# Two attention and expert layers on one core: values one key tile at a time, spreads multiplied from PSUM, top-8 routing, and an order of the seams to match

## The chip, the cores and the metric

The kernel runs on one core of a Trainium2 chip (trn2). The metric is the device time of one execution in microseconds (us). The core's engines work side by side, each through its own list of instructions in order, and wait for one another through semaphores: PE (TensorE) multiplies into the eight banks of PSUM, DVE (VectorE) and ACT (ScalarE) read those banks and work elementwise, POOL (GpSimd) does small work beside them, and SP's queue issues most transfers.

## What is computed

The input x has 2 sequences of 256 tokens with 128 features, the context 2 sequences of 512 keys. Four blocks follow one another, each added to its input.

```python
x = x + _L0_xattn_ref(_layernorm(x), ctx, ctx, mask, ...)   # 16 heads of 8, masked softmax
x = x + _L0_ffn_ref(_layernorm(x), ...)    # 16 experts of 96, top 4 in the best 2 of 4 groups, + shared expert
x = x + _L1_xattn_ref(_layernorm(x), ctx, ctx, ...)         # has a norm of its own (ln_g, ln_b) inside, no mask
x = x + _L1_ffn_ref(_layernorm(x), ...)    # 8 experts of 256 with a norm inside, top 2, norm at the end
# routing of L0: w = scores of the chosen experts / their sum * 2.5
# hact = silu(g) * u * combine[:, :, None];  y = einsum('nei,ehi->nh', hact, w2) + shared
```

In layer 1, x is normed twice before the queries are made: `_layernorm(x)`, then `_layer_norm(q, ln_g, ln_b)`.

## The kernel before, in words

The four blocks are written out by hand for each engine, in the order in which that engine is to run them; nothing is scheduled by a program. The sequences are called b = 0 and 1, the layers l = 0 and 1, and a head of both sequences together n (0 to 31 in a layer).

**Attention** runs in steps s = 0 to 40 (`attention`, L581 on PE, L1051 on DVE, L1321 on ACT), a head for each step, in a pipeline. In step s, PE multiplies the scores of head s by rows (`score_rows`, L351: two matmuls of 512 columns, banks 0 and 1), DVE takes their maximum (`head_max`: L819 in layer 0, where the mask's bias is added, L822 in layer 1), POOL splits two heads' maxima into three bf16 parts (L1517 to L1520), PE transposes these (`max_transpose`, L368, in odd steps) and ACT copies them into the stack of queries (`max_copy`, L1280). Five steps behind, PE multiplies the scores of head s-5 by columns, less the maximum (`score_cols`: L395 adds the mask's bias in layer 0, L399; four key tiles of 128, in two halves), and ACT takes their exponential (L1295). From step 9 on PE multiplies the probabilities of four heads at a time by the values (`values`, L422): four heads lie side by side in 32 columns of the array each, and the four key tiles are added up in bank 6. Before the change two key tiles are multiplied in every odd step, 8 matmuls in the program, each two passes (16 entries) in the trace. ACT then copies bank 6 (`o_copy`, L1302), PE transposes it (`o_transpose`, L432) and DVE divides (`divide`, L832 and L834). Steps 32 to 40 have no new rows, and the last step with columns is 36.

**Seam work** hangs on the steps: each engine has a list of (step, function). For sequence 0 these are the transposition of the attention (`att_transpose`, L439), the output projection (L446), its addition and the norm (`add_attention`, L850; `normalise`, L772), the transposed tokens (L326, L786), the router's logits (L456), their exponential (L1315), and the routing on DVE (`route0`, parts 0 to 3; `route1`). On DVE a step of s-0.5 stands between the two maxima of step s. All of it uses bank 7 (`MISC`), one user at a time (`misc_free`).

**Routing** finds an expert's rank by comparing each value with each other (`ranks`, L861 to L869, with a table `tie` that breaks ties): 16 x 16 comparisons for each token in part 2 of `route0`, 4 x 4 in part 1, 8 x 8 in `route1`.

**Experts of layer 0** are in 7 units for each sequence, six of two 128-row tiles and a seventh, the shared expert. A unit is `up0` on PE (L510, L511: f32, 256 columns, two passes each), `silu` on ACT (L1353), `hidden0` on DVE (L971: times the second product, from PSUM; L973: times the combine weights), and `down0` on PE (L527, added up in bank 6). The combine weights are spread over the rows of a tile by a matmul with a selection matrix (`spread0`, L487, bank 7), which ACT copies to SBUF (`c_evacuate`, L1339). For sequence 0 the products of `up0` rotate through three pairs of banks, for sequence 1 through two. The norms before the queries of layer 1 are two passes on DVE (`normalise("a1")`, `norm_stats("a1n")`, `normalise("a1n")`), with two roots on POOL. The query parts go through DRAM and back (`q_out`, `q_in`), which rearranges them by head, in one transfer for 16 heads in layer 1.

**Experts of layer 1** (L547 to L577 on PE, L994 and L1005 on DVE, L1383 on ACT) are changed by their routing alone.

At the start the transposed mask is loaded on SP's queue behind the first eight heads' keys and queries (L1653), and DVE turns it into a bias in step 2 (`column_bias`, L1102).

## Time and profile before

| | us |
|---|---|
| median of 2 runs | 282.66 (282.05 to 283.28) |
| the profiled execution's own time | 282.63 |
| its span, first to last instruction | 281.1 |
| PE busy | 235.9 (84%) |
| DVE busy | 198.8 (71%) |
| ACT busy | 158.0 (56%) |
| POOL busy | 80.3 (29%) |

Busy is the union of an engine's instructions; since matmuls overlap in their ends, PE's figure is not its share of its peak. The span is what the views show; 1.5 us of the execution lie outside it. The mean granted clock of PE is 0.957 of full speed.

### The profile page before, as it was taken

What the parts mean: (1) busy time and instruction counts of PE and PEld (TensorE: products, weight loads), DVE (VectorE), ACT (ScalarE), POOL (GpSimd) and SP (SyncE); (2) the same over time, 40 slices, a digit from 0 to 9 for tenths busy, and PEclk for the clock granted to TensorE, in tenths of its full rate; (3) what the DMA queues carried; (4) which work ended last, traced back from release to release, by engine and by line L of the source; (5) the groups of instructions that cost most, each with busy time, mean ns of one, the idle gap of its engine ahead of it and who ended that gap; (6) DMA issues with size and microseconds to landing.
All of it is one profiled execution on the core that took longest, in us unless ns stands there. A gap on an engine that the chain in (4) does not pass through costs nothing.

```text
span 281.1 us, 5133 instructions
## 1 busy us (share of the span) xinstructions
PE 235.9 (84%) x1650; PEld 142.4 (51%) x1662; DVE 198.8 (71%) x605; ACT 158.0 (56%) x224; POOL 80.3 (29%) x228
## 2 busy tenths in 40 slices
PE   3798899999868978888897789999998899789860
PEld 2463445554434656666576334444444456558560
DVE  7848957776666554797766984877777648899934
ACT  6592987667636722542332453777767746746640
POOL 4551432665121000100300341444413203523501
PEclk9999999999999996999999955999999999999997
DMA  7589699301100286000042660500000000000000
...
DMA packets 18059, 20.54 MB, mean 73 GB/s; under 512 B 1449, under 2 KB 15633, under 8 KB 17561
## 3 DMA queue, kind: packets, MB, share of 16 engines
...
q8 instruction: 13, 0.21, 0.3%
...
## 4 chain that ended last, share of the span: by engine, by line
PE 46%; DVE 28%; issue 8%; ACT 7%; DMA 5%; POOL 3%; SPq 1%; DVEq 1%; POOLq 0%; ACTq 0%
PE bank L422 10%; PE bank L351 8%; PE bank L399 6%; DVE row_max L822 4%; DVE st L994 3%; PE bank L527 3%; PE bank L395 3%; PE bank L510 3%; ACT probs L1295 3%; DMA probs<-in_maskT 3%; DVE shared_area L1024 2%; PE bank L511 2%; PE bank L577 2%; DVE early L1005 2%; PE bank L368 2%
## 5 line engine op out<-in xcount | busy, mean ns | idle before, releaser
L1295 ACT ACTIVATE probs<-bank 128x1024 f32<-128x1024 f32 x64 | 65.3, 1024 | 29.9 <-PE bank L399 25.0
L819 DVE CUSTOM_DVE_ANT_0 discard<-bank,bias_q 128x512 bf16<-128x512 f32 x64 | 42.5, 691 | 21.1 <-PE bank L351 18.9
L351 PE MATMUL bank<-k_stack,q_stack 72*128 72x512 bf16 x128 | 51.2, 402 | 4.8 <-DVE row_max L822 1.8
L399 PE MATMUL bank<-q_stack,k_stack 102*128 102x256 bf16 x256 | 50.8, 283 | 1.2 <-ACT q_stack L1280 0.5
L822 DVE TENSOR_REDUCE row_max<-bank 128x1 f32<-128x512 f32 x64 | 40.8, 683 | 12.2 <-PE bank L351 11.6
L422 PE MATMUL bank<-probs,v_ext 128*32 128x256 f32 x512 | 35.1, 392 | 1.4 <-ACT o_sb L1302 1.0
L399 PEld LDWEIGHTS bank<-q_stack,k_stack 102*128 102x128 bf16 x256 | 25.2, 102 | 19.6 <-issue 3.6
L1517 POOL CAST max_part<-row_max 128x4 bf16<-128x4 f32 x32 | 6.2, 194 | 85.1 <-DVE row_max L822 50.5
L1280 ACT COPY q_stack<-bank 6x512 bf16<-6x512 bf16 x32 | 18.5, 578 | 20.1 <-PE bank L368 19.7
L351 PEld LDWEIGHTS bank<-k_stack,q_stack 72*128 72x128 bf16 x128 | 12.6, 99 | 25.1 <-DVE row_max L822 11.2
L1383 ACT ACTIVATE early<-bank,col 128x256 f32<-128x256 f32 x32 | 15.4, 563 | 13.2 <-PE bank L562 13.2
L395 PE MATMUL bank<-bias_k,idb 128*128 128x512 bf16 x54 | 20.5, 379 | 2.2 <-DVE bias_k L1102 1.3
L422 PEld LDWEIGHTS bank<-probs,v_ext 128*32 128x32 f32 x512 | 14.4, 110 | 14.0 <-issue 7.3
L577 PE MATMUL bank<-experts_w,early 128*128 128x128 f32 x128 | 16.0, 278 | 3.0 <-DVE shared_area L1024 2.9
L577 PEld LDWEIGHTS bank<-experts_w,early 128*128 128x128 f32 x128 | 15.1, 192 | 5.7 <-DVE shared_area L1024 4.3
L510 PE MATMUL bank<-xT_f,experts_w 128*128 128x256 f32 (+1 forms) x52 | 16.8, 405 | 0.0
L1339 ACT COPY early<-bank 128x512 f32<-128x512 f32 x12 | 7.0, 584 | 16.1 <-PE bank L487 16.1
L547 PE MATMUL bank<-experts_w,xT_one 128*128 128x512 f32 x32 | 15.5, 602 | 0.5 <-DVE early L1005 0.3
L527 PE MATMUL bank<-experts_w,early 128*128 128x128 f32 x96 | 14.5, 304 | 1.5 <-DVE early L973 1.4
L511 PE MATMUL bank<-xT_f,experts_w 128*128 128x256 f32 (+1 forms) x52 | 15.5, 379 | 0.0
L1353 ACT ACTIVATE early<-bank 128x512 f32<-128x512 f32 x12 | 7.2, 598 | 14.7 <-PE bank L511 14.4
L527 PEld LDWEIGHTS bank<-experts_w,early 128*128 128x128 f32 x96 | 13.5, 214 | 3.3 <-DVE early L973 2.2
...
## 6 DMA issues: line engine op xcount, KB each, us to landing
...
```

The source lines that it names most:

```text
L351: mm(bank[:, qt, :], q_stack[0:STACK, b, h, qt * 128:(qt + 1) * 128], k_stack[0:STACK, b, h, :], start=True, stop=True).then_inc(for_max, 1)
L395: mm(bank[:, at + kts[0] // 2, :], idb[:, :], bias_k[:, kts[0]:kts[0] + 2, :].rearrange("p t q -> p (t q)"), start=True, stop=False)
L399: last = mm(o, k_stack[:, b, h, kt * 128:(kt + 1) * 128], q_stack[:, b, h, :], start=(l == 1), stop=(l == 1 or kt == kts[-1]))
L422: last = mm(bank[VW * j:VW * (j + 1), OUT, 0:S], v_ext[l][:, b * KT + kt, h * (DK + 1):h * (DK + 1) + VW], probs[:, (g * HG + j) % (2 * HG ...
L510: mm(bank[0:m, at + j, 0:S], wg0_sb[:, t * 128:t * 128 + m], xT["f0"][b][:, :], start=True, stop=True)
L511: last = mm(bank[0:m, at + j, S:2 * S], wu0_sb[:, t * 128:t * 128 + m], xT["f0"][b][:, :], start=True, stop=True)
L527: last = mm(bank[:, OUT, t * D:(t + 1) * D], hid0[0:m, u % 2, j, t * 128:(t + 1) * 128], w, start=(i == 0 and j == 0 and t == 0), stop=sha ...
L577: last = mm(bank[:, OUT, (e * QT + t) * D:(e * QT + t + 1) * D], hid1[:, w % 2, 2 * e + half, t * 128:(t + 1) * 128], wd1_sb[:, 2 * (2 * i ...
L819: ins = dve.tensor_tensor_reduce(discard[:, qt, :], bank[:, qt, :], bias_q[:, qt, :], 1.0, LOWEST, ALU.add, ALU.max, o)
L822: ins = dve.tensor_reduce(o, bank[:, qt, :], AX.X, ALU.max)
L1280: act.copy(q_stack[MAX_ROW:ROWS_K, b, h:h + MG, :], bank[MAX_ROW:ROWS_K, MISC, 0:S // 2].bitcast(BF16).unsqueeze(1) .to_broadcast([ROWS_K ...
L1295: act.activation(probs[:, n % (2 * HG), :], bank[:, at:at + 2, :].rearrange("p a n -> p (a n)"), ACT.Exp, scale=SCALE).then_inc(exp_done, 1)
```

## The change

1. **Values by key tile.** `values(g, kt)` multiplies one key tile, 4 matmuls, in every step from 9 to 40, in place of two tiles in every odd step. Both halves of `score_cols` now stand together, before the second matmul of `score_rows`.
2. **Early second mask.** Its load stands behind the first mask's on SP's queue.
3. **Spreads multiplied from PSUM.** `weighed0` reads the spread weights in banks 0 and 1 in turn (the last in bank 7); ACT's copies are gone. `up0` rotates through two pairs of banks (2, 3 and 4, 5) for both sequences, and the shared expert's first unit uses bank 0.
4. **Shared expert first** for sequence 0 (it needs no routing), last for sequence 1.
5. **Top-8 routing.** `take` (DVE's MAX and MATCH_REPLACE) finds the largest two or four in place of `ranks`; the table of ties and its load and cast are gone.
6. **Two norms of layer 2 in one**: one pass with a root that holds both.
7. **Seam work at odd steps**, and new hand-written orders for the seam and the experts; the tables of both activation functions are loaded by hand around the second router exponential; the first four heads' queries of layer 1 come in a transfer of their own.

```diff
-            def values(g, pair):
+            def values(g, kt):
...
-                for kt in range(2 * pair, 2 * pair + 2):
-                    for j in range(HG):
+                for j in range(HG):
...
-                    if s >= PV_LAG and (s - PV_LAG) % 2 == 0:
-                        values(l * B * NG + (s - PV_LAG) // HG, (s - PV_LAG) % HG // 2)
+                    if s >= PV_LAG:
+                        values(l * B * NG + (s - PV_LAG) // HG, (s - PV_LAG) % HG)
...
+        SHARED = T0 // 2
+        UNITS = [[SHARED, *range(SHARED)], [*range(SHARED), SHARED]]
+        def up_bank(u):
+            return (2, 4)[u % 2] if u else 0
+        def spread_bank(b, i):
+            n = b * SHARED + i
+            return MISC if n == B * SHARED - 1 else n % 2
...
             def spread0(b, i):
...
+                if n >= 2:
+                    pe.wait_ge(hid0_ready, unit(*divmod(n - 2, SHARED)) + 1)
...
             def up0(b, i):
...
-                if before >= 0:
-                    pe.wait_ge(hid0_ready, before + 1)
+                if u >= 3:
+                    pe.wait_ge(hid0_ready, u - 1)
...
-            def ranks(values, e, beats_ge, beats_gt):
...
+            def take(chosen, n, values, width):
                 for t in range(QT):
+                    (then if t == QT - 1 else noted)(dve.max(r_top8[:, t, :], values[:, t, 0:width]))
+                then(copy(chosen[:, :, 0:n], r_top8[:, :, 0:n]))
                 for t in range(QT):
+                    (then if t == QT - 1 else noted)(dve.match_replace(r_left[:, t, 0:width], chosen[:, t, :],
+                                                                       values[:, t, 0:width], TAKEN))
...
+            def weighed0(b, i):
+                u = unit(b, i)
+                dve.wait_ge(c_spread, b * SHARED + i + 1)
+                c = spread_bank(b, i)
+                tt(hid0[:, u % 2], gated[:, u % 2], bank[:, c, :].rearrange("p (j s) -> p j s", j=2), ALU.mult)\
+                    .then_inc(hid0_ready, 1)
...
-            normalise("a1", 0, res[2][0])
-            norm_stats("a1n", 0, norm["a1"][0])
             hidden0(1, 1)
-            normalise("a1n", 0, norm["a1"][0])
+            normalise("a1n", 0, res[2][0])
...
+                if n == "a1n":
+                    then(pool.tensor_scalar(var_eps[:, :], mean_var[n, b][:, :, 1], 1.0 + EPS, EPS * EPS, ALU.mult, ALU.add))
...
             silu(0, 2)
+            load_table(6, ACT.Exp)
+            gate_exponential(0, 1)
+            load_table(2, ACT.Silu)
             silu(0, 3)
...
-            q_in(2, every, q_stacked[2])
+            q_in(2, slice(0, HG), heads_stacked[0])
+            q_in(2, slice(HG, H), q_stacked[2])
```

On DVE the seam of layer 0 moves from 29, 29.5, 30.5, 31, 31, 33.5, 34 and 39 (add, normalise, copy, routing parts 0 to 3, with part 3 last) to 29.5, 30.5, 31.5, 34, 34, 36 and 36; on PE the output projection from 28 to 29, the tokens from 30 to 31, the logits from 31 to 33. On PE, `keep_busy(1, 6)` (six matmuls of 512 columns for nobody) stands ahead of the second transposition of the combine weights.

PE's instructions in two steps in the middle of layer 0's attention. L351 is a half of the rows, L395 and L399 the columns, L368 the maxima, L422 the values. Before, an odd step and the start of the next:

```order
L351 MATMUL bank<-k_stack,q_stack 128x512
L395 MATMUL bank<-bias_k,idb 128x512
L399 MATMUL bank<-q_stack,k_stack 128x256 x2
L351 MATMUL bank<-k_stack,q_stack 128x512
L368 MATMUL bank<-idb,max_part 128x128 x2
L395 MATMUL bank<-bias_k,idb 128x512
L399 MATMUL bank<-q_stack,k_stack 128x256 x2
L422 MATMUL bank<-probs,v_ext 32x256 x8
L351 MATMUL bank<-k_stack,q_stack 128x512
```

After, the end of an odd step and an even step (L364 are the rows, L408 and L412 the columns, L444 the transposed outputs, L434 the values):

```order
L434 MATMUL bank<-probs,v_ext 32x256 x4
L364 MATMUL bank<-k_stack,q_stack 128x512
L408 MATMUL bank<-bias_k,idb 128x512
L412 MATMUL bank<-q_stack,k_stack 128x256 x2
L408 MATMUL bank<-bias_k,idb 128x512
L412 MATMUL bank<-q_stack,k_stack 128x256 x2
L364 MATMUL bank<-k_stack,q_stack 128x512
L444 MATMUL bank<-idf,o_sb 128x128 x2
L434 MATMUL bank<-probs,v_ext 32x256 x4
```

The block of 8 has become two blocks of 4, one for each step, and the columns stand in one piece.

DVE's instructions in the routing of sequence 1, among the experts. L971 and L973 are a unit's two multiplications, L861 to L869 are `ranks`. Before:

```order
L861 TENSOR_TENSOR bias_q<-r_biased 128x512
L862 TENSOR_TENSOR bias_q<-r_biased 128x512
L864 TENSOR_TENSOR bias_q<-bias_q,tie 128x256 x2
L867 TENSOR_TENSOR bias_q<-bias_q 128x256 x2
L869 TENSOR_REDUCE r_rank<-bias_q 128x32
L971 TENSOR_TENSOR early<-early,bank 128x512
L973 TENSOR_TENSOR early<-early 128x512
```

After, with L994 and L1001 for a unit's two multiplications:

```order
L994 TENSOR_TENSOR early<-early,bank 128x512
L1001 TENSOR_TENSOR early<-early,bank 128x512
L885 MAX bias_q<-r_biased 128x8 x2
L886 COPY bias_q<-bias_q 128x2x4
L888 MATCH_REPLACE bias_q<-bias_q,r_biased 128x16 x2
L929 SCALAR_TENSOR_TENSOR combine<-bias_q,r_score 128x32
```

Seven instructions over 256 or 512 elements have become five over 16 or fewer, and they stand behind the last unit that needs no weights of sequence 1. The second multiplication of a unit now reads a bank.

PE's instructions behind the last block of values of layer 0's attention. L487 is a spread, L466 the transposed combine weights, L527 a `down0`. Before:

```order
L432 MATMUL bank<-idf,o_sb 128x128 x2
L510 MATMUL bank<-xT_f,experts_w 128x256
L511 MATMUL bank<-xT_f,experts_w 128x256
L510 MATMUL bank<-xT_f,experts_w 128x256
L511 MATMUL bank<-xT_f,experts_w 128x256
L466 MATMUL bank<-idb,c_part 48x128 x2
L487 MATMUL bank<-c_rows,sel 128x256 x4
L439 MATMUL bank<-idf,att 128x128 x2
L487 MATMUL bank<-c_rows,sel 128x256 x2
L527 MATMUL bank<-experts_w,early 128x128 x4
L446 MATMUL bank<-aw,attT 128x128 x2
```

After (L480 the weights, L531 and L532 an `up0`, L508 a spread, L550 a `down0`):

```order
L480 MATMUL bank<-idb,c_part 48x128 x2
L444 MATMUL bank<-idf,o_sb 128x128 x2
L531 MATMUL bank<-xT_f,experts_w 128x256
L532 MATMUL bank<-xT_f,experts_w 128x256
L531 MATMUL bank<-xT_f,experts_w 128x256
L532 MATMUL bank<-xT_f,experts_w 128x256
L508 MATMUL bank<-c_rows,sel 128x256 x2
L451 MATMUL bank<-idf,att 128x128 x2
L550 MATMUL bank<-wsd_sb,early 128x128 x2
L508 MATMUL bank<-c_rows,sel 128x256 x2
L458 MATMUL bank<-aw,attT 128x128 x2
```

The combine weights are wanted two units of `up0` earlier, and the shared expert's `down0` stands where PE waited for a spread.

## Rows read from the trace of the kernel before

**Rows 1.** The page: granted clock in 40 slices of 7 us, in tenths of full speed.

```profile
PEclk9999999999999996999999955999999999999997
```

**Rows 2.** The chain in order of time, whole span: start us, us, what.

```profile
40.01 1.00 PE bank L422 x16
...
72.89 1.00 PE bank L422 x16
...
89.86 1.07 PE bank L422 x16
...
98.09 1.00 PE bank L422 x16
...
145.52 1.78 PE bank L527 x16
...
153.83 0.89 PE bank L527 x8
...
175.97 1.00 PE bank L422 x16
...
205.56 1.00 PE bank L422 x16
```

**Rows 3.** Timeline of PE around one block of values, layer 0.

```profile
47.74 0.38 PE L399 MATMUL bank<-q_stack,k_stack 102*128 102x256 bf16 x2
48.05 1.07 PE L422 MATMUL bank<-probs,v_ext 128*32 128x256 f32 x16
49.05 0.39 PE L351 MATMUL bank<-k_stack,q_stack 72*128 72x512 bf16 x1
49.28 0.38 PE L395 MATMUL bank<-bias_k,idb 128*128 128x512 bf16 x1
```

**Rows 4.** Timeline of DVE in layer 1, behind a block of values at 187.0.

```profile
188.43 1.29 DVE L822 TENSOR_REDUCE row_max<-bank 128x1 f32<-128x512 f32 x2 [1.04 <-PE bank L351]
```

**Rows 5.** Timeline of DVE at the start: the bias waits for the mask.

```profile
24.82 0.69 DVE L1102 TENSOR_SCALAR bias_k<-probs 128x1024 bf16<-128x1024 int32 x1 [0.47 <-DMA probs<-in_maskT]
```

**Rows 6.** PE's waits, 40 to 92 us: us in total, times, longest.

```profile
PE bank L368 <- DVEq L851: 1.3, 1, 1.3
```

**Rows 7.** Timeline of PE in an `up0`.

```profile
148.53 0.59 PE L510 MATMUL bank<-xT_f,experts_w 128*128 128x256 f32 x2
148.96 0.59 PE L511 MATMUL bank<-xT_f,experts_w 128*128 128x256 f32 x2
```

**Rows 8.** Groups of instructions, 99 to 155.6 us: busy us, mean ns, idle before.

```profile
L973 DVE TENSOR_TENSOR early<-early 128x512 f32<-128x512 f32 x12 | 8.3, 692 | 0.9 <-ACT early L1339 0.5
...
L971 DVE TENSOR_TENSOR early<-early,bank 128x512 f32<-128x512 f32 x12 | 8.2, 681 | 5.9 <-ACT early L1353 3.9 <-PE bank L527 1.1 <-DVE xT_f L786 0.3
```

**Rows 9.** The chain in the second routing: 16 x 16 comparisons.

```profile
123.28 0.60 DVE bias_q L861
...
125.57 0.70 DVE r_rank L869
```

**Rows 10.** Timeline of DVE in the same routing: two of the 4 x 4 comparisons.

```profile
119.89 0.19 DVE L861 TENSOR_TENSOR bias_q<-r_gsum 128x32 bf16<-128x32 f32 x1
120.00 0.18 DVE L862 TENSOR_TENSOR bias_q<-r_gsum 128x32 bf16<-128x32 f32 x1
```

**Rows 11.** PE's waits, 99 to 155.6 us: us in total, times, longest.

```profile
PE bank L487 <- ACTq L1341: 1.9, 2, 1.1
PE bank L351 <- issue: 1.5, 1, 1.5
```

**Rows 12.** Timeline of ACT around the second router exponential.

```profile
115.94 1.28 ACT L1315 ACT_TABLE_LOAD   x1
117.23 0.20 ACT L1315 ACTIVATE r_exp<-bank 128x32 f32<-128x32 f32 x1
```

**Rows 13.** Windows: us, PE, PEld, DVE, ACT, POOL busy (x), granted clock, DMA share, GB/s.

```profile
161.50:169.50 8.00, 7.03 (x27) 3.04 (x25) 6.90 (x17) 3.92 (x5) 3.51 (x12) 0.50 0.54 171
169.50:175.20 5.70, 5.70 (x29) 2.48 (x28) 2.31 (x5) 2.35 (x3) 0.80 (x4) 0.51 0.01 3
```

375 lines of the change are left out of this document (178 added, 197 removed).

## The prediction

> **What bounds the kernel now.** I read the page first: PE is busy 84% of the span and DVE 71%, and the granted clock is full but for a dip in slice 16 and a longer one in slices 24 and 25 [rows 1]. So I read the chain in order of time, with the blocks of values as milestones, since PE runs one in every second step [rows 2]. It cuts the span into stages. Layer 0's attention: 16 steps in 72.89 - 40.01 = 32.9 us, 2.05 a step; then 8 steps with the seam in 17.0 us to 89.86, then 9.2 us to the end of the last block at 99.1. Layer 0's experts: 99.1 to about 155.6, just behind the last `down0` of a two-tile unit at 153.83, 56.5 us. The start of layer 1's attention: 155.6 to 175.97, 20.4 us. Its 16 steady steps: 205.56 - 175.97 = 29.6 us, 1.85 a step. The rest is 75.5 us.
>
> For each stage I asked what waits. In layer 0's steady steps PE waits for nearly nothing: a pair of steps holds 4 halves of rows and 4 biases (512 columns, 49.28 - 49.05 = 0.23 each), 8 column matmuls (0.11), a block of values (1.09, below), 0.11 for a transposed maximum and 0.11 for half a transposed output, 4.0 us of the 4.1 [rows 3]. In layer 1 there is no bias, so PE has only 3.1 us of work in the 3.70 of a pair. There DVE starves while PE is in a block of values: behind the block of 187.0, DVE's next maximum had waited 1.04 us when it began at 188.43 [rows 4]. Afterwards PE waits for DVE in its turn.
>
> **The change, part by part.** The sum is made against the profiled execution's own 282.6 us (span 281.1, and 1.5 outside, which nothing here touches); the median of the runs is the same 282.7.
>
> *Values by key tile, layer 0.* Entering and leaving a block costs something. Two column matmuls begin at 47.74 and want 0.22, but the block begins at 48.05: 0.09 lost. It lasts 1.00 to the next matmul at 49.05, for four rounds of four heads at about 0.22, 0.88: 0.12 lost [rows 3]. Twice as many blocks thus cost 0.21 a pair where PE is the bound: steps 9 to 24, 8 pairs, **+1.8**. If only one crossing counts it is +0.8, if layer 1 pays too and gains nothing, +3.5.
>
> [...]
>
> *Values by key tile, layer 1.* PE's pair becomes 3.1 + 0.2 = 3.3. DVE's pair is four maxima at 1.29/2 = 0.65 [rows 4] and half a division (0.3), 2.9, so PE is late next, with small stalls: I take 3.35. (3.70 - 3.35) x 8 = **-2.8**. Bounds: -3.2 (3.3) and 0 (DVE still starves for as long in all).
>
> *Early second mask.* DVE idles 0.47 for it at 24.82 [rows 5]; also the second half of the rows of step 3 no longer stands behind the bias. **-0.7**. Cover: the keys' trip to DRAM now shares the queue with 0.5 MB of mask, but its reader is held by SP's other issues for over a microsecond. If that cover fails, +2 instead.
>
> *Seams of layer 0, steps 25 to 32.* 17.0 us for 8 steps from 72.89. PE's longest wait in it is 1.3 [rows 6], for a user of bank 7 whose DVE reader stands behind a maximum; two more are of the same kind. At odd steps a whole step lies between writer and next user. I walked both lists: the wait for the division goes, 0.4 stays at the transposed output of step 30 and about 0.7 at the tokens: **-2.1**. Steps 33 to 40: four more blocks cost 0.4 to 0.8, a single-tile `up0` saves itself for later: **+0.3**.
>
> *Experts of layer 0, 56.5 us.* PE's work: two entries of `up0` take 148.96 - 148.53 = 0.43 [rows 7], eight 1.73; `down0` is 8 entries of 1.78/16 = 0.11 [rows 2], 0.9; a spread as two column matmuls, 0.22; so 2.85 x 12, and 2 x 1.3 for the shared expert, 1.8 for eight halves of rows and 3 for the rest, 42. DVE's multiplications are 12 x 1.37 [rows 8]. What goes:
> the ranks of sequence 1: 123.28 to 126.27, 3.0, for 16 x 16 [rows 9], and the seven small instructions for 4 x 4, against two `take`s of five. MAX and MATCH_REPLACE are not in the trace. A small DVE instruction starts 0.11 behind one it needn't wait for, and takes 0.18 [rows 10], the reduction in rows 9 takes 0.70; five in a `take` give 0.6 to 3.0. I take 0.9, by the small ones, as they have 16 elements or fewer. For 16 x 16 that saves 2.1, for 4 x 4 some 0.2, and 0.3 are multiplications left out: 2.6; bounds 0 and 3.2.
> Sequence 0's routing ends before PE has done its first units instead of at 101; spreads no longer wait for ACT (PE waited 1.9 in two of them) [rows 11]; together about 4.
> The double norm: normalise, two statistics, a root on POOL, 1.9.
> The wait for layer 1's queries at 151, 1.5 [rows 11]: the first four heads' transfer is a quarter, and DVE reaches it earlier.
> Against that: six matmuls of `keep_busy` (1.3); two pairs of banks instead of three for sequence 0; and weights of sequence 1 that come behind the last free unit, where PE waits about 2. The multiplication from PSUM costs what it did: 681 ns with a bank, 692 without [rows 8]. Walking both lists unit by unit gives 48 us with every start on time; I allow two more: 50, **-6.5**. Bounds: -9 and -2 (only the two waits of rows 11 go, less 1.4 of `keep_busy`). ACT's copies are worth nothing but by these waits: ACT is busy 56% of the span.
>
> On ACT, each table load takes 1.28 us, and the exponential starts 0.01 after it [rows 12]. Both loads were there before; now they stand in a row with the exponential, the first ahead of its wait, the second ahead of `silu(0, 3)`. The Trainium skill (ScalarE: Activation LUTs, What ACT_TABLE_LOAD costs) adds a drain of 1.38 us to each switch, 2.66 in all. By that rule `silu(0, 3)` would come 1.4 later with PE waiting for its `down0`, and the total 1.4 more. Rows 12 show no such drain.
>
> *Start of layer 1's attention, 20.4 us.* 7 steps at 1.6 and 1.5 for the rows ahead are 12.7; the rest is seam of sequence 1 and a clock at half speed, 14 us from 161.5 to 175.2 [rows 13]. While PE was the bound there (169.5 to 175.2) that cost 2.9. The norm saves 1.9. If the clock dips again the stage is 18.4, if not 15.5: **-3.0**, nearer the first case, since the steps before the dip look much the same.
>
> *Rest.* Steps 27 to 40 of layer 1: fewer stalls at seams, one block more a pair: **-0.6**. Its 8 x 8 ranks, less than the 3.0 of the 16 x 16, twice, become `take`s: **-0.3**, most of it beside PE.
>
> Sum: +1.8 - 2.8 - 0.7 - 2.1 + 0.3 - 6.5 - 3.0 - 0.6 - 0.3 = -13.9. 282.6 - 13.9 = 268.7, say **269**; its own range 265 to 273.
>
> **The rivals.**
> *The split costs and gives nothing.* For it: the gaps of rows 3. Against: DVE's wait of 1.04 right behind a block. Layer 1's -2.8 falls away and a little is lost: 272.5.
> *The clock decides.* It dipped among the experts (slice 16) and for 14 us in layer 1 [rows 1, 13]. Without dips, 265.5; with a longer one in either stage, 272 to 274. By the Trainium skill (TensorE: Matmul & The Clock Gate, What's actually happening) the throttled state is the default and activity releases it, which the trace fits in so far as the first dip follows a stretch of PE's waits; fewer waits then speak for the fast case.
> *The experts keep their pace.* Chains of weights, multiplication and `down0` bind, not the work removed: the stage gives 2, and the seams 1: 275. For it: DVE is idle for 5.9 us before L971, waiting for others [rows 8]. Against: two of these others are removed.
> *Slower: two pairs of banks bind.* A product may start only when the unit two before is weighed, and the spread's bank hangs on the same event. If DVE's order makes that one before, a unit costs 1.73 + 0.3 + 0.6 + 1.4 + 0.9 = 4.9 us instead of 2.85. At 2.1 a unit the gain of 13.9 is gone from the seventh serial unit on; all twelve give 294. Against: the old kernel lived with two pairs in sequence 1, and units from 141.7 on ran at PE's pace.
> *The early mask delays the first heads.* +2.7 against my term: 271.5.
>
> **How the numbers follow.** My forecast 0.55; the split 0.1, the clock 0.15, the experts 0.12, the mask 0.04, the banks 0.04. The forecast's own 265 to 273 holds the first two and most of the clock's case. To leave out no more than 2 in 10 I go to 263 (every term near its better bound) and up to 277 (the experts' rival and one more). A measurement of this kernel can tell about 2% from no change, 277.0 to 288.3. The experts' rival together with the split's or the clock's is there: within 2% 0.09. Slower needs the banks: 0.03. Faster 0.88.
>
> **What would show each step.** The blocks of values of the steady steps 2.15 us apart in layer 0 (2.05 before) and 1.68 in layer 1 (1.85). The first exponential 0.7 earlier. Steps 25 to 32 in 15 us. The experts in 50 us, no wait for queries before the rows of layer 1, and a `take` of 0.9 us. The start of layer 1's attention in 15.5 or 18.4, by the clock. I am wrong if layer 1's pace stays at 1.85, if the experts take over 54 us, or if PE waits at `up0` for the unit two before.

## The result, and the profile after

The changed kernel takes 278.42 us (median of 11 runs, 277.76 to 280.36), the kernel before 283.28 beside it (10 runs, 282.05 to 287.46): a ratio of 0.983, 95% interval 0.979 to 0.987. It is 4.9 us faster where some 14 were forecast, and the time lies outside the forecast's range of 265 to 273. Here and below the ratios and their intervals leave out slow executions, those over 1.5% above the fastest of their kernel, while medians and ranges hold all of them.

Page of the changed kernel, span, engines and clock, which answers to [rows 1]:

```profile
span 276.0 us, 5099 instructions
PE 239.4 (87%) x1657; PEld 140.6 (51%) x1670; DVE 191.7 (69%) x590; ACT 150.7 (55%) x213; POOL 77.4 (28%) x223
PEclk9999999999999999999999655999999999999997
```

DVE's and ACT's work has shrunk as meant, and the dip of slice 16 is gone. The long dip has grown from two slices to three, and starts sooner.

To see where the time went I cut the span by the blocks of values, as the forecast did, but put the boundary of layer 1's steady part at step 13 instead of 11, since the clock of before is full again by then. Windows of the changed kernel (us, then busy time of PE, PEld, DVE, ACT and POOL with counts, granted clock, DMA share, GB/s):

```profile
35.28:68.89 33.61, 33.08 (x276) 16.13 (x279) 23.40 (x71) 23.95 (x30) 15.57 (x42) 1.00 0.45 122
68.89:87.09 18.20, 17.14 (x143) 8.76 (x145) 11.76 (x39) 11.49 (x15) 5.21 (x19) 1.00 0.07 23
87.09:96.36 9.27, 8.88 (x95) 4.41 (x94) 6.17 (x46) 6.51 (x9) 0.00 (x0) 1.00 0.18 40
96.36:147.93 51.57, 45.94 (x269) 35.22 (x263) 33.13 (x99) 12.52 (x21) 3.11 (x8) 1.00 0.28 63
147.93:174.90 26.97, 23.89 (x113) 10.04 (x112) 18.30 (x37) 11.55 (x16) 6.40 (x25) 0.62 0.49 162
174.90:198.26 23.36, 23.36 (x221) 11.76 (x219) 19.77 (x37) 18.41 (x24) 10.24 (x35) 1.00 0.01 2
198.26:221.97 23.71, 19.89 (x188) 9.44 (x186) 14.33 (x51) 16.14 (x23) 5.01 (x18) 1.00 0.00 1
221.97:276.00 54.03, 39.81 (x252) 29.21 (x244) 38.65 (x150) 25.71 (x52) 16.19 (x36) 0.97 0.02 6
```

Against before, with the forecast's term (its -2.8 for eight pairs of layer 1 is -2.45 for seven, and -0.35 goes to the stage ahead):

| stage | before | after | change | forecast |
|---|---|---|---|---|
| start to the values of step 9 | 35.32 | 35.28 | 0.0 | -0.7 |
| layer 0, steps 9 to 25 | 32.91 | 33.61 | +0.7 | +1.8 |
| steps 25 to 33 | 21.64 | 18.20 | -3.4 | -2.1 |
| step 33 to the last values | 8.85 | 9.27 | +0.4 | +0.3 |
| experts of layer 0, to the shared `down0` | 56.65 | 51.57 | -5.1 | -6.5 |
| shared `down0` to step 13 of layer 1 | 24.14 | 26.97 | **+2.8** | -3.35 |
| layer 1, steps 13 to 27 | 25.98 | 23.36 | -2.6 | -2.45 |
| step 27 to the last values | 21.25 | 23.71 | **+2.5** | -0.6 |
| the rest | 54.37 | 54.03 | -0.3 | -0.3 |

Two stages hold most of the miss. The first, from the shared `down0` to step 13 of layer 1, runs three quarters of its time at half the clock:

```profile
150.00:153.20 3.20, 1.76 (x11) 0.84 (x11) 3.08 (x11) 0.50 (x2) 1.70 (x6) 1.00 0.94 387
153.20:173.70 20.50, 18.93 (x84) 7.83 (x84) 12.48 (x22) 10.31 (x12) 4.50 (x18) 0.50 0.46 145
```

PE was busy for 1.76 of the 3.20 us ahead of the fall, waiting for a DVE that was busy for 3.08. The stretch at half the clock lasts 20.5 us, and 13.65 in [rows 13]. In the second stage, from step 27 on, PE is busy for 19.89 us where it was busy for 19.02 before, and waits for the rest. Timeline around layer 1's step 29 (start, us, engine, line; at the end the idle time before and its releaser):

```profile
203.20 0.68 PE L458 MATMUL bank<-aw,shared_area 128*128 128x128 f32 x4 [0.23 <-ACTq L1318]
203.72 0.38 PE L364 MATMUL bank<-k_stack,q_stack 72*128 72x512 bf16 x1
...
204.74 0.41 DVE L876 TENSOR_TENSOR res<-bank,res_bias 128x256 f32<-128x256 f32 x1
205.36 0.41 PE L444 MATMUL bank<-idf,o_sb 128*128 128x128 f32 x2 [0.61 <-DVEq L877]
```

The output projection (L458) of step 29 fills bank 7 at 203.2; its reader on DVE (L876) stands behind the maximum of the next step's first half, so it reads at 204.74; and step 30's transposed output (L444), which needs the bank, waits. The forecast had put a whole step between writer and next user of bank 7 by the odd steps. `o_transpose`, which comes in each fourth step, 30 among them, uses that bank too: in layer 0's seam the forecast left 0.4 us for it, in layer 1's term nothing.

The duration of `take` itself was forecast right. The one of 16 experts on DVE:

```profile
119.33 0.25 DVE L885 MAX8 bias_q<-r_biased 128x8 f32<-128x16 f32 x2
119.61 0.17 DVE L886 COPY bias_q<-bias_q 128x8 f32<-128x8 f32 x1
119.82 0.09 DVE L888 MATCH_VALUE_LOAD bias_q<-bias_q,r_biased 128x8 f32 x1
119.90 0.16 DVE L888 MATCH_REPLACE8 bias_q<-bias_q,r_biased 128x16 f32<-128x16 f32 x1
119.98 0.08 DVE L888 MATCH_VALUE_LOAD bias_q<-bias_q,r_biased 128x8 f32 x1
120.04 0.16 DVE L888 MATCH_REPLACE8 bias_q<-bias_q,r_biased 128x16 f32<-128x16 f32 x1
```

From 119.33 to 120.20, 0.87 us, against the forecast's 0.9.

### The profile page after: what moved, and what is told of

The parts are those of the page before. It is cut to its first block, busy times and chain, and to the rows that moved or that the text cites. A ratio compares the mean times of both kernels' runs of the same rounds, so it can differ in the third digit from the quotient of the medians.

```text
span 276.0 us, 5099 instructions
## 1 busy us (share of the span) xinstructions
PE 239.4 (87%) x1657; PEld 140.6 (51%) x1670; DVE 191.7 (69%) x590; ACT 150.7 (55%) x213; POOL 77.4 (28%) x223
## 4 chain that ended last, share of the span: by engine, by line
PE 65%; DVE 16%; issue 7%; ACT 5%; POOL 3%; DMA 2%; DVEq 0%; POOLq 0%; SPq 0%; ACTq 0%
PE bank L434 11%; PE bank L364 11%; PE bank L412 10%; PE bank L531 4%; PE bank L408 4%; PE bank L550 4%; PE bank L532 4%; PE bank L370 3%; PE bank L600 3%; DVE row_max L848 3%; DVE st L1030 2%; PE bank L570 2%; DMA x_sb<-in_x 2%; PE bank L444 1%; PE bank L381 1%
## 5 line engine op out<-in xcount | busy, mean ns | idle before, releaser
L1329 ACT ACTIVATE probs<-bank 128x1024 f32<-128x1024 f32 x64 | 64.4, 1023 | 14.7 <-PE bank L412 9.2
L845 DVE CUSTOM_DVE_ANT_0 discard<-bank,bias_q 128x512 bf16<-128x512 f32 x64 | 43.3, 690 | 19.8 <-PE bank L364 18.8
L364 PE MATMUL bank<-k_stack,q_stack 72*128 72x512 bf16 x128 | 51.7, 411 | 4.2 <-DVE row_max L848 2.7
L848 DVE TENSOR_REDUCE row_max<-bank 128x1 f32<-128x512 f32 x64 | 42.4, 687 | 14.9 <-PE bank L364 11.6
L412 PE MATMUL bank<-q_stack,k_stack 102*128 102x256 bf16 x256 | 46.9, 288 | 1.3 <-ACT q_stack L1314 0.4
L434 PE MATMUL bank<-probs,v_ext 128*32 128x256 f32 x512 | 41.8, 405 | 1.1 <-ACT o_sb L1336 1.1
L412 PEld LDWEIGHTS bank<-q_stack,k_stack 102*128 102x128 bf16 x256 | 26.2, 103 | 18.7 <-issue 3.8
L364 PEld LDWEIGHTS bank<-k_stack,q_stack 72*128 72x128 bf16 x128 | 12.7, 100 | 28.8 <-issue 12.4
L408 PE MATMUL bank<-bias_k,idb 128*128 128x512 bf16 x54 | 20.5, 380 | 0.0
L600 PE MATMUL bank<-experts_w,early 128*128 128x128 f32 x128 | 16.0, 278 | 2.9 <-DVE shared_area L1060 2.0
L600 PEld LDWEIGHTS bank<-experts_w,early 128*128 128x128 f32 x128 | 15.1, 192 | 5.7 <-DVE shared_area L1060 4.2
L434 PEld LDWEIGHTS bank<-probs,v_ext 128*32 128x32 f32 x512 | 10.8, 110 | 13.6 <-issue 8.8
L531 PE MATMUL bank<-xT_f,experts_w 128*128 128x256 f32 (+1 forms) x52 | 16.1, 391 | 0.0
L550 PE MATMUL bank<-experts_w,early 128*128 128x128 f32 x96 | 13.4, 282 | 2.8 <-DVE early L1001 2.8
L532 PE MATMUL bank<-xT_f,experts_w 128*128 128x256 f32 (+1 forms) x52 | 15.5, 379 | 0.0
L550 PEld LDWEIGHTS bank<-experts_w,early 128*128 128x128 f32 x96 | 12.0, 191 | 4.7 <-DVE early L1001 3.9
L1060 DVE SCALAR_TENSOR_TENSOR shared_area<-bank,combine,shared_area 128x128 f32<-128x128 f32 x32 | 9.7, 345 | 5.6 <-PE bank L600 5.0
```

Of the source, the lines that this page charges most:

```text
L364: mm(bank[:, qt, :], q_stack[0:STACK, b, h, qt * 128:(qt + 1) * 128], k_stack[0:STACK, b, h, :], start=True, stop=True).then_inc(for_max, 1)
L408: mm(bank[:, at + kts[0] // 2, :], idb[:, :], bias_k[:, kts[0]:kts[0] + 2, :].rearrange("p t q -> p (t q)"), start=True, stop=False)
L412: last = mm(o, k_stack[:, b, h, kt * 128:(kt + 1) * 128], q_stack[:, b, h, :], start=(l == 1), stop=(l == 1 or kt == kts[-1]))
L434: last = mm(bank[VW * j:VW * (j + 1), OUT, 0:S], v_ext[l][:, b * KT + kt, h * (DK + 1):h * (DK + 1) + VW], probs[:, (g * HG + j) % (2 * HG ...
L531: mm(bank[0:m, at + j, 0:S], wg0_sb[:, t * 128:t * 128 + m], xT["f0"][b][:, :], start=True, stop=True)
L532: last = mm(bank[0:m, at + j, S:2 * S], wu0_sb[:, t * 128:t * 128 + m], xT["f0"][b][:, :], start=True, stop=True)
```

## The experiments

All stage lengths come from one profiled execution of each kernel, cut as above. Between steps 9 of layer 0 and the last values of layer 1, a stage that an edit doesn't touch repeats to 0.02 us while the clock is full, so an edit's effect is read from its own stage, and the clock's apart from it. The exception is steps 13 to 27 of the kernel before, which lie between 25.96 and 26.13 us in its variants. In brackets stands how long the clock was at half in the stage. before_seam, pairs_l0_order, seam_out28 and mask_late ran once each, so their whole time says little. All times in us.

| kernel | 9-25 | 25-33 | 33-last | experts | to step 13 | 13-27 | 27-last | whole, median |
|---|---|---|---|---|---|---|---|---|
| before | 32.91 | 21.64 | 8.85 | 56.65 (6.8) | 24.14 (13.7) | 25.98 | 21.25 | 283.3 |
| after | 33.61 | 18.20 | 9.27 | 51.57 | 26.97 (20.5) | 23.36 | 23.71 | 278.4 |
| fill_l1 | 33.62 | 18.20 | 9.27 | 53.17 (3.4) | 20.93 | 23.36 | 24.74 (3.4) | 275.3 |
| seam_l1_old | 33.61 | 18.19 | 9.27 | 53.23 (3.4) | 23.96 (13.7) | 23.37 | 21.79 | 278.7 |
| pairs_l0 | 32.03 | 18.06 | 9.11 | 53.22 (3.4) | 23.97 (13.7) | 23.37 | 23.70 | 274.9 |
| before_split | 33.87 | 20.45 | 9.43 | 55.63 (3.4) | 27.36 (22.0) | 25.78 (5.3) | 21.75 | 284.2 |
| no_keep_busy | 33.62 | 18.20 | 9.27 | 51.96 (3.4) | 27.67 (21.4) | 26.06 (5.9) | 23.72 | 278.9 |
| order_seq1 | 33.62 | 18.20 | 9.27 | 51.28 (3.4) | 23.94 (13.7) | 23.36 | 23.71 | 275.7 |
| before_take | 32.92 | 21.64 | 8.85 | 55.43 (6.8) | 23.62 (10.2) | 26.13 | 21.24 | 282.6 |
| before_norm | 32.92 | 21.65 | 8.85 | 55.36 (3.4) | 21.36 (3.4) | 26.09 | 21.25 | 283.3 |
| before_fill | 32.90 | 23.11 (3.4) | 8.85 | 54.73 | 21.38 | 25.96 | 21.23 | 280.5 |
| before_seam | 32.91 | 18.91 | 9.31 | 55.68 (3.4) | 24.31 (13.7) | 26.05 | 21.24 | 283.9 |
| pairs_l0_order | 32.91 | 18.91 | 9.11 | 51.57 | 26.93 (20.5) | 23.36 | 23.71 | 277.7 |
| seam_out28 | 33.61 | 18.20 | 9.27 | 51.58 | 26.98 (20.5) | 23.36 | 22.49 | 278.1 |
| best3 | 32.03 | 18.06 | 9.12 | 49.12 | 20.71 | 23.37 | 20.89 | 264.9 |

**fill_l1: keep PE busy at the start of layer 1's attention.**

```diff
+ FILL = {4: (2, 3), 5: (2, 2), 6: (2, 2), 7: (1, 2), 8: (1, 2)}
  score_rows(n, 0)
+ if l == 1 and s in FILL: keep_busy(5 if s == 4 else OUT, FILL[s][0])
...
+ if l == 1 and s in FILL: keep_busy(5 if s == 4 else OUT, FILL[s][1])
```

> The changed kernel, with 3 to 5 matmuls that keep TensorE busy in each of steps 4 to 8 of layer 1's attention (they write a bank that nobody reads; 3 to 5 of some 0.22 us a step). Theory A (TensorE's waits for VectorE between 148 and 153 us are what the clock falls after): the granted clock stays full or nearly so between 153 and 174 us, where it was 0.50; the values blocks of steps 9 and 13 come 2 us and 6 us earlier, and the time is 278.4 - 5 to 6 = 272.5 to 273.5 us. Theory B (the fall comes from something else that the stage always has, such as the transfers of the second layer's weights at 390 GB/s from 150 us on): the clock falls near 153 us all the same, the added matmuls cost up to 0.4 us a step at half speed, and the time is 278.5 to 280.5 us.

Measured 275.26 us, ratio 0.975 (0.969 to 0.981). With these matmuls, called the filler below, the clock does not fall in this stage:

```profile
149.60:153.20 3.60, 3.52 (x19) 1.50 (x19) 3.51 (x9) 0.80 (x3) 0.99 (x5) 1.00 0.61 198
...
151.70:155.20 3.50, 3.33 (x20) 1.64 (x18) 3.39 (x10) 0.80 (x2) 1.69 (x6) 1.00 0.97 396
...
153.20:156.00 2.80, 2.63 (x18) 1.44 (x16) 2.71 (x7) 1.02 (x2) 1.30 (x5) 1.00 1.02 427
156.00:170.50 14.50, 12.66 (x97) 6.42 (x96) 11.94 (x22) 9.42 (x12) 4.11 (x16) 1.00 0.49 150
```

The stage takes 20.93 instead of 26.97 us. The stretch from 151.70 lies as far behind the shared `down0` as the one from 150.00 in the changed kernel: the transfers are as heavy (396 and 387 GB/s) and DVE is as busy, but PE is busy for 3.33 of 3.50 us, and the clock stays full there and at 427 GB/s behind it. So the transfers are not what it falls with; theory A. Step 13 came 6.0 us earlier after the shared `down0`, as A said; step 9 only 1.7. Part of the gain is given back by three falls of 3.4 us each in the profiled execution (276.60 us), near 128, 217 and 261 us, and the whole stays 1.8 us above A's range.

**seam_l1_old and seam_out28: layer 1's seam steps as before, all of them or the output projection's alone.**

```diff
-  (29, lambda: out_projection(1, 0)),
+  (28, lambda: out_projection(1, 0)),
-  (27.5, lambda: attT_copy(1, 0)), (29.5, lambda: add_attention(1, 0)),
+  (27, lambda: attT_copy(1, 0)), (28, lambda: add_attention(1, 0)),
```

> The changed kernel, with layer 1's seam steps (output projection, gate, routing, statistics, exponential) back where they stood before. Theory A (the new places lose the 2.5 us between step 27 and the last block of layer 1, since the output projection at step 29 is followed by its reader half a step later and the next user of bank 7 at step 30): step 27 to the last block takes 21.5 to 22.3 us instead of 23.7, and the time is 276.2 to 277.0 us. Theory B (the twelve more entries into and exits from a values block and the later up1 cost it): 23.5 us and 278.2 us, or more, since the old places want two steps without values.

> The changed kernel with only layer 1's output projection back at step 28 and VectorE's copy and addition around it back at 27 and 28. Theory A (bank 7 is the cause: at step 29 the projection's reader stands behind a maximum while the transposed output of step 30 waits for it): steps 27 to 33 in 12.0 us instead of 12.8, and 1.0 us or less of the rest's 10.9. Theory B (the gate, the routing and the statistics at 33.5 to 37 cost it): steps 27 to 33 as they were, 12.8 us, and 10.9 behind them.

From step 27 on, 21.79 and 22.49 us instead of 23.71. With the projection alone, steps 27 to 33 take 11.56 instead of 12.77, and the steps behind stay at 10.93:

```profile
198.25:209.81 11.56, 10.30 (x99) 5.46 (x98) 8.68 (x21) 8.42 (x12) 3.31 (x14) 1.00 0.01 1
209.81:220.74 10.93, 9.10 (x89) 4.12 (x90) 5.70 (x30) 7.61 (x12) 1.71 (x4) 1.00 0.00 0
```

So bank 7 cost 1.2 us, somewhat more than theory A had, and the later places of up1, gate, routing and statistics 1.2 more behind step 33 (10.94 to 9.78 with all of them back), while those between cost 0.5 when they go back (11.55 to 12.01). seam_l1_old as a whole takes 278.74 us, but its four runs lie between 274.3 us at a clock of 0.962, the profiled one, and 280.4 at 0.939, so that this says little on 1.9 us.

**pairs_l0 and before_split: the split undone in layer 0, and the split alone.**

```diff
-  if s >= PV_LAG: values(g, (s - PV_LAG) % HG)
+  whole = l == 0
+  if s >= PV_LAG and not (whole and (s - PV_LAG) % 2): values(g, range(kt, kt + 1 + whole))
```

> The changed kernel, with two key tiles per block of values again in layer 0 alone. Theory A (a block's entry and exit are paid where TensorE is the bound; the trace after shows 0.7 us more in steps 9 to 25): steps 9 to 25 in 32.9 us instead of 33.6, steps 25 to the last block 0 to 0.5 us shorter, and the time is 277.2 to 277.8 us. Theory B (in layer 0 too the shorter blocks shorten the waits of the seam, which gained 1.3 us more than forecast): steps 25 to 33 take 1 us more than 18.2, and the time is 278.6 to 279.4 us.

> The kernel before, with the values by key tile in both layers and nothing else changed. Theory A (the split alone makes layer 1's steady pace): layer 1's 16 steps in 26.7 us instead of 29.6 (1.67 a step), layer 0's 16 steps 0.7 us longer, in the seams 0.5 us lost: 280.9 us at 283.3 before. Theory B (the pace of layer 1 also hangs on the other changes): layer 1 at 1.75 or more a step, and 282.5 to 284 us.

pairs_l0: 274.87 us, ratio 0.973 (0.967 to 0.978). Steps 9 to 25 take 32.03 instead of 33.61: the split costs 1.58 there, for 8 more blocks 0.20 each, and 0.3 behind them. Theory A, but 0.9 better than before was, which neither theory had. (The whole fell by more than 1.9 since the clock's long fall was 13.7 us here.) before_split's clock was at half until 186.8 us, so its pace in layer 1 is read behind that: steps 17 to 27 take 16.73 us (190.55 to 207.28), 1.67 a step, what the changed kernel has. The split alone makes that pace, theory A; in layer 0's seam it also gave 1.2, where in the changed kernel it costs 0.1, and in steps 9 to 25 it costs 0.96, not 1.58. So what the split is worth in layer 0 hangs on the order around it. The whole shows no gain: 284.23 us, ratio 0.993 (0.985 to 1.001), with ten runs from 279.3 us at a clock of 0.970 to 288.6 at 0.928.

**pairs_l0_order and before_seam: what else made layer 0 faster.**

```diff
   score_cols(m, range(0, KT // 2))
-  score_cols(m, range(KT // 2, KT))
   score_rows(n, 1)
   max_transpose(...)
+  score_cols(m, range(KT // 2, KT))
```

> The changed kernel with two key tiles per block in layer 0 (pairs_l0), and in layer 0's steps the order of before too: first half of the column scores, second half of the rows, transposed maximum, second half of the column scores. Theory A (the order of the change, both halves of the columns ahead of the rows, is what makes pairs_l0 0.9 us faster than before in steps 9 to 25): 32.9 us in steps 9 to 25 again. Theory B (something else does, such as the mask loaded early): 32.0 us as in pairs_l0.

> The kernel before, with layer 0's seam work at the changed kernel's odd steps (output projection, tokens, gate, routing) and nothing else changed. Forecast: 2.1 us less in steps 25 to 33, 19.5 instead of 21.6 us. Theory A (the places alone make the whole gain of the seam): 18.1 to 18.7 us, as in the changed kernel with two key tiles per block. Theory B (the places give their 2.1 and the order within a step the rest): 19.3 to 19.8 us.

With the old order inside a step, steps 9 to 25 take 32.91 us and steps 25 to 33 18.91: to 0.01 us what before and before_seam have. So the seam's odd steps give 2.7 of the 21.64, and the order within a step 0.9 in each of the two stages, with two key tiles per block; with one it gives at most 0.3 in steps 9 to 25 (33.87 in before_split, 33.61 in the changed kernel). Theory A in the first. before_seam's 18.91 lies between its two theories: the places give more than their 2.1, and the order the rest. Its whole, 283.9 us, shows nothing of it, since step 9 came 3 us later there (38.27 us), with a fall of the clock at 27 us. What in the order makes the 0.9 is open. The one difference that shows all through the stage is the start of a block of values: 0.20 or 0.31 us behind the last column matmul's start in the old order, 0.15 behind the last transposed maximum's in the new one. A bias matmul starts 0.22 to 0.23 us after a row matmul in both, but for one gap of 1.0 in the old order.

**before_fill: before at the full clock in both stages.** It has four times three idle matmuls in the experts between 103 and 107 us, and the 19 of fill_l1 in layer 1's steps 4 to 8 (the expectation counts 17).

> The kernel before, with matmuls that keep TensorE busy where it waits in layer 0's experts between 103 and 107 us (four times three), and in steps 4 to 8 of layer 1's attention (17 in all), and nothing else changed. It shows both stages of before at the full clock. Theory A (the clock, not the work removed, made much of the experts' gain, and hid nothing at the start of layer 1): the experts take 54.0 to 55.0 us instead of 56.6, and the shared down0 to step 13 of layer 1 takes 21.0 to 21.5 us, against 20.9 for the changed kernel at the full clock, so that the change gains under 0.6 us there; 278 us in all. Theory B (the clock cost nothing in the experts, and at full clock the norm and the rest gain the 1.9 to 3 us of the forecast): 56 us or more for the experts, 22.8 to 24 us for the start of layer 1; 281 us in all.

```profile
100.17:154.90 54.73, 47.28 (x271) 34.59 (x265) 38.94 (x116) 18.91 (x32) 4.17 (x10) 1.00 0.27 59
154.90:176.28 21.38, 18.94 (x130) 9.12 (x131) 19.18 (x43) 11.66 (x17) 7.43 (x27) 1.00 0.52 176
```

Theory A in both stages; the whole, 280.45 us, lies between the theories, for the clock fell for 3.4 us in steps 25 to 33 and once more in the tail. The clock had cost before 1.9 us in the experts, so of the changed kernel's -5.1 there 3.2 are work and waits. And with the filler in both, the whole change gains 0.45 us at the start of layer 1 (21.38 to 20.93), not 3.35. That is a comparison of kernels with idle matmuls in them. Without, there is one at an equal fall: it begins 6 us behind the shared `down0` and lasts 13.7 us in before and in three variants of the changed kernel:

```profile
155.37:179.51 24.14, 21.24 (x113) 9.08 (x113) 19.34 (x43) 11.69 (x17) 7.51 (x27) 0.72 0.46 155
147.97:171.94 23.97, 20.83 (x112) 9.08 (x112) 18.26 (x37) 11.34 (x16) 6.40 (x25) 0.72 0.55 179
```

The first line is before's, the second pairs_l0's; seam_l1_old has 23.96 and order_seq1 23.94. That is 0.2 us less. What the change gives at the full clock without filler, no run shows.

**before_take and before_norm: two of the removals alone.** The routing by `take` and the one norm, each in the kernel before.

> The kernel before, with the routing by the eight largest (take) in place of the ranks and nothing else changed. The forecast's term: experts 2.6 us shorter, 54.0 instead of 56.6 us, and 0.3 in layer 1. Theory A (the ranks of 120 to 127 us stand on the path, VectorE being busy 9.3 of 10 us): 53.8 to 54.2 us, and 280.4 us in all at 283.3 before. Theory B (others wait as long: the products from 130.9 us on hang on units that TensorE is late with): 55.5 us or more, and 282 us or more in all.

> The kernel before, with layer 2's two norms in one and nothing else changed. The forecast's term: 1.9 us in the experts' stage and 1.9 in the start of layer 1's attention. Theory A (both on the path): experts 54.7 instead of 56.6 us, steps up to 9 of layer 1 1.9 us shorter, 279.5 us. Theory B (TensorE has units in store while VectorE norms): under 0.7 us in each, and 282 us or more in all, apart from the clock, whose fall may move.

before_take: 282.56 us, ratio 0.996 (0.9925 to 0.9999). DVE's busy time in the experts falls from 38.86 to 36.28 us, by the forecast's 2.6, and the stage by 1.2 at the same time at half the clock. before_norm: 283.33 us, 0.9935 (0.989 to 0.998). In the experts `take` alone lands at 55.43 and the norm at 55.36 us, against 55.63 in before_split and 55.68 in before_seam with as long a fall as before_norm's, so that the norm gives 0.3 there: both near theory B.

In the start of layer 1 it is otherwise. The whole stage takes 21.36 us in before_norm and 21.38 in before_fill, but before_norm has 3.4 us at half the clock in it. Cut at steps 9 and 11 (before_norm first, then before_fill):

```profile
154.37:166.29 11.92, 8.74 (x50) 3.71 (x50) 11.33 (x25) 6.06 (x10) 4.27 (x16) 1.00 0.78 265
166.29:172.12 5.83, 5.17 (x33) 2.31 (x33) 3.08 (x7) 2.63 (x4) 0.80 (x4) 0.71 0.00 0
```

```profile
154.90:168.42 13.52, 11.90 (x68) 5.75 (x68) 12.68 (x31) 6.15 (x10) 5.18 (x18) 1.00 0.68 234
168.42:172.68 4.26, 3.59 (x33) 1.85 (x33) 2.90 (x7) 2.63 (x4) 0.79 (x4) 1.00 0.00 0
```

With the clock full in both, before_norm is at step 9 1.6 us sooner; 0.3 of that is the filler's, by which before_fill's norm begins later. So the one norm gives 1.3 to 1.6 us here, near the forecast's 1.9 and theory A, and the fall that follows takes 1.6 back.

**no_keep_busy and order_seq1: the start of sequence 1's experts.** The first line is PE's and in both kernels, the rest DVE's and in order_seq1 alone.

```diff
-  keep_busy(1, 6)
   combine_transpose(0, 1)
...
+  gated0(1, 0)
   c_copy(0, 1)
   add_experts0(0)
-  hidden0(1, 0)
+  weighed0(1, 0)
```

Timeline of PE at that place in the changed kernel:

```profile
123.03 1.24 PE L370 MATMUL bank<-early,idb 128*128 128x512 bf16 x5
124.20 0.29 PE L480 MATMUL bank<-idb,c_part 128*48 128x128 bf16 x2
124.97 0.59 PE L508 MATMUL bank<-c_rows,sel 48*128 48x256 bf16 x4 [0.48 <-issue]
127.70 0.49 PE L550 MATMUL bank<-experts_w,early 128*128 128x128 f32 x2 [2.13 <-DVE early L1001]
```

And of DVE:

```profile
122.15 0.19 DVE L940 TENSOR_TENSOR c_part<-c_rest,c_part 128x32 bf16<-128x32 f32 x1
124.53 0.28 DVE L949 COPY c_rows<-bank 48x256 bf16<-48x256 bf16 x1 [2.19 <-PE bank L480]
125.06 0.49 DVE L1014 TENSOR_TENSOR res<-bank,res 128x128 f32<-128x128 f32 x2 [0.24 <-DVE c_rows L949]
```

The weights are ready at 122.34, and DVE has then stood for 2.2 us when it goes on at 124.53, since PE runs idle matmuls ahead of the transposes.

> The changed kernel without the six matmuls of keep_busy(1, 6) ahead of sequence 1's combine_transpose. Theory A (they stand on the path: the routing parts are ready at 122.3 us, up0 ends at 122.8, and the transposes that VectorE waits for begin only at 124.2 us): layer 0's experts take 1.2 us less, 50.4 instead of 51.6 us, if the clock is full there (1.6 us more with a short fall of 3.4 us, as three of the other runs have it near 128 us). Theory B (VectorE and the weights bind here, the six lie in a wait): 51.4 to 51.6 us. In all 277.2 or 278.4 us.

> The changed kernel without keep_busy(1, 6), and with VectorE's gated0(1, 0) ahead of c_copy(0, 1) and weighed0(1, 0) behind add_experts0(0), so that neither stands between the copied weights and the first product of sequence 1. Theory A (VectorE's order there costs what TensorE waited 2.1 us at 127.7 us for): down0(1, 0) comes 2.0 to 2.5 us earlier and the experts take 49.1 to 49.6 us. Theory B (VectorE has no slack behind it, and the next units give it back): 50.4 us, as without keep_busy alone. In all 276.1 or 277.2 us with the clock as it was.

no_keep_busy takes 278.89 us (276.89 to 283.67), 0.9815 (0.975 to 0.988). The experts take 51.96 and 51.28 us, each with 3.4 us at half the clock. Against pairs_l0 and seam_l1_old, which have the same fall (53.22), that is 1.3 and 1.9 less: theory A in the first, and 0.1 us short of A's range in the second, where the order gives 0.7 beside the 1.3. order_seq1: 275.66 us, 0.9735 (0.968 to 0.979).

**mask_late: the second mask loaded where it was.**

> The changed kernel with the second mask loaded where it was before, behind the first eight heads' transfers, and nothing else changed. Theory A (the early mask helps the first exponential and something behind takes it back): the first exponential 0.5 to 0.8 us later after the first maximum (6.8 instead of 6.0 us), and values of step 9 within 0.2 us of where they are, 14.7 us behind the first maximum. Theory B (the forecast: the gain stays): step 9 0.7 us later.

The values of step 9 come 15.82 us behind the first maximum instead of 14.66, 1.2 us later: theory B. But that is one execution, and with the late load the mask does not always land at the same time. DVE's bias in mask_late, and in before_split, which has the late load too:

```profile
25.61 0.69 DVE L1138 TENSOR_SCALAR bias_k<-probs 128x1024 bf16<-128x1024 int32 x1 [1.05 <-DMA probs<-in_maskT]
```

```profile
24.29 0.69 DVE L1101 TENSOR_SCALAR bias_k<-probs 128x1024 bf16<-128x1024 int32 x1
```

In the seven kernels with the late load DVE waited for it for 0, 0, 0.47, 0.55, 0.71, 1.05 and 1.67 us; in the thirteen with the early one never. So the early mask is worth what that wait was: 0.6 us against before's own trace (14.92, where before_split has 14.34), 1.2 against mask_late's. What took the gain is again the order within a step: with the old order and the early mask (pairs_l0_order) the values come after 14.13. Putting both halves of the columns ahead of the rows costs 0.5 us here.

**The kernels that beat both.** best1 takes the edits of pairs_l0, seam_l1_old, order_seq1 and fill_l1 together, best1_nofill leaves out the last. best2 adds three idle matmuls where PE waits for sequence 1's first product, and two maxima ahead of the last weighed product; best3 two key tiles per block in layer 1 from step 29 on; best4 moves ScalarE's sign copies and mixes the seam's places.

> The changed kernel with three of the edits tried so far: two key tiles per block in layer 0, layer 1's seam steps where they stood before, and VectorE's order without keep_busy(1, 6). If the three add up (1.9, 1.9 and 2.0 us) it takes 272.6 us with the clock falling once near 127 us and for 14 us from 154 us on; if the clock falls for longer, as it may with a faster VectorE, 275 to 276 us. If VectorE or the clock gives back what the order saves, the experts take 51.3 us or more.

> As best1_nofill, and with the matmuls that keep TensorE busy in steps 4 to 8 of layer 1's attention. If the four effects add up: 269 to 270.5 us, the clock full from 131 us to the tail; if the clock falls elsewhere for it, as at 216 and 261 us in the run of the filler alone, 271 to 273 us.

> As best1, with three matmuls that keep TensorE busy behind the first spreads of sequence 1 (where it waits for the first product), and with the first two maxima of layer 1 between the gated and the weighed product of sequence 1's last routed unit. If TensorE's wait near 126 us is what the short fall of the clock follows, the fall near 127 us is gone (1.6 us less), and TensorE's wait of 1.4 us ahead of the rows of layer 1's second head shrinks to 0.4: 267.5 to 269 us. If neither: as best1.

> best2 with two key tiles per block in layer 1 too from step 29 on. If a block's entry and exit cost there what they cost in layer 0 (0.1 us each): steps 29 to 40 take 0.5 us less, 21.3 instead of 21.8 us from step 27 on, and 265.8 us in all. If VectorE starves in blocks of two there as in the steady steps: 22.3 us, and 266.8.

> best3 with ScalarE's two key sign copies of sequence 1 (1.9 us each) at steps 11 and 15 instead of 5 and 8, and a mix of layer 1's seam places: output projection at 28, up1 at 34, the transposed weights at 36 as before, the gate's shift and the routing at 33.5 to 35. If ScalarE takes the mask's gain back: the values of step 9 0.5 to 1.2 us earlier (13.5 to 14.2 us behind the first maximum). If the places add up: 20.4 us instead of 20.9 from step 27 to the last block. In all 263.4 to 264.4 us; 265 if neither holds.

| kernel | median, range, runs | ratio to before, 95% |
|---|---|---|
| best1_nofill | 272.17, 268.26 to 276.58, 4 | - |
| best1 | 266.99, 265.51 to 267.22, 6 | 0.942, 0.939 to 0.945 |
| best2 | 266.34, 265.13 to 268.21, 6 | 0.940, 0.937 to 0.944 |
| best3 | 264.94, 264.62 to 266.61, 4 | 0.936, 0.927 to 0.945 |
| best4 | 269.30, 267.66 to 269.43, 4 | 0.947, 0.939 to 0.955 |

The stages add up, as best3's row of the table shows. Beside the sum, what the filler gives is steadiness: without it four runs spread over 8.3 us (clocks of 0.967 to 0.939), with it six over 1.7 (0.992 to 0.986). best1 came out 2 us below the expectation, since no short fall near 127 us came in it; so best2 could not tell whether its idle matmuls prevent that one. Its maxima did what was said of them: PE's wait ahead of the second head's rows went from 1.37 to 0.44 us, and the experts from 49.60 to 49.11. Without its filler (best1_nofill) step 13 came 24.07 us behind the shared `down0`, with 13.7 at half the clock, where best1 has 20.99. best3's split undone from step 29 on gave 0.9 (21.79 to 20.89), more than the 0.5 expected. best3's page:

```profile
PE 230.4 (88%) x1674; PEld 142.4 (54%) x1686; DVE 190.4 (72%) x590; ACT 150.4 (57%) x213; POOL 77.4 (29%) x223
PEclk9999999999999999999999999999999999999997
```

And its window of the start of layer 1:

```profile
143.86:164.57 20.71, 18.69 (x131) 9.52 (x131) 18.01 (x37) 11.01 (x14) 6.40 (x25) 1.00 0.59 194
```

best4 refuted both of its ideas: the values of step 9 stay at 14.68 us behind the first maximum; the sign copies of 1.9 us, now in the steady steps, cost 2.3 us there (34.30 for steps 9 to 25); and the mixed places give 21.48 from step 27 on, 0.6 more than best3. A fall of 3.4 us, which best3 did not have, cost it 1.7 more in the experts (50.77).

## Why the prediction was wrong, by its own steps

The step that failed is the term for the start of layer 1's attention: -3.0 was forecast, +2.8 came. It took the clock's fall to be like before's or none, and it was 20.5 us long instead of 13.7, which costs 3.0 us (26.97 against 23.94 to 23.97); and of the gain it named, 0.2 came at an equal fall. The second is the term for the rest, -0.6, which put nothing for the moved seam and came out at +2.5.

- *Values by key tile, layer 0, +1.8.* Near in size in the changed kernel: 1.58, 0.20 for each of the eight new blocks, against 0.21 from the two gaps in [rows 3]. In the kernel before the same split costs 0.96.
- *Layer 1, -2.8.* Right: -2.6 in 14 steps, 1.67 a step against the 1.68 named.
- *Early mask, -0.7.* It gives as much as the wait for the mask was, 0.6 against before's trace, but the order within a step, of which the forecast priced only that the rows no longer stand behind the bias, took 0.5 back. Net 0.0 at step 9. The forecast took one execution's wait of 0.47 for the kernel's own; it lies between 0 and 1.67.
- *Seams of layer 0, -2.1 and +0.3.* -2.7 by the places, -0.9 by the order, +0.1 by the split, taken in this order; then +0.4. The order of the columns within a step was priced at nothing in layer 0. These misses were on the good side, and by luck, since no step of the forecast had the order in it: layer 0's attention came out at -2.4 where -0.7 was forecast.
- *Experts, -6.5.* Two steps failed. The removals were counted at their full busy time on DVE: `take` 2.6 where alone it gave 1.2, the norm 1.9 where it gave 0.3. And the clock at half for 6.8 us in before was read off [rows 1] and given no price in this term: it had cost 1.9, which the change got back. Net -5.1, so that without the clock it would have been -3.2, half of the forecast. The 1.5 for the queries came only in part: that wait is gone, but at the same place PE waits 1.37 for a maximum of DVE, and taking 0.93 of this away (best2) gave 0.5. The six matmuls of `keep_busy` cost the 1.3 that were charged.
- *Start of layer 1, -3.0.* **This is the step that failed most.** The clock's loss was put at a fall like before's, or none. Filled, and so at the full clock, the stage of before takes 2.8 less (24.14 to 21.38), that of the changed kernel 6.0 (26.97 to 20.93): the fall is 20.5 us long instead of 13.7. Why it is longer is open. At an equal fall the change gave 0.2, and 0.45 with the filler in both, where the forecast had 1.9 for the norm alone. The norm was not wrong: alone, it gives 1.3 to 1.6 up to step 9 at the full clock. So something else in the change takes about as much back, and no run separates it. The change also moved sequence 1's work to earlier steps here (addition from 4.5 to 3.5, tokens from 8 to 7, query projection from 10 to 8, its parts from 10 to 8.5) and put the halves of the columns together; the forecast priced neither.
- *Rest, -0.6.* Wrong in sign: +2.5. 0.5 is the split, 1.2 bank 7 between output projection and transposed output, 1.2 the places behind step 33, less 0.5 for those between. The forecast walks the lists for layer 0's seam only; layer 1's steps are 0.4 us shorter, and its term says no more than "fewer stalls at seams".
- *Ranks of layer 1, -0.3.* The rest is 0.3 shorter, but not shown to be so by `take`: before_take has 56.33 us there and before_norm, with falls as long, 56.02.

Of the rivals, the clock's is the one that came true. Its price of 272 to 274 for a longer fall stood on the other terms, and was too low: 278.4. The banks' rival did not show: no PE wait stood at `up0` for the unit two before.

The Trainium skill (ScalarE: Activation LUTs, What ACT_TABLE_LOAD costs) has a drain of 1.38 us at each switch beside the load's 1.28. The trace has the load's 1.28 and no drain, ahead of the load (0.1 us behind the activation before it) or behind it, as in [rows 12]; the measurement decides, and the forecast was right to leave the drain out of its sum.

```profile
109.99 0.20 ACT L1349 ACTIVATE r_exp<-bank 128x32 f32<-128x32 f32 x1 [1.70 <-PE bank L468]
110.29 1.28 ACT L1267 ACT_TABLE_LOAD   x1
111.58 0.20 ACT L1267 ACTIVATE table<-minus_half 128x1 f32<-128x1 f32 x1
111.69 0.58 ACT L1377 ACTIVATE early<-bank 128x512 f32<-128x512 f32 x1
```
